# One-core adaptive-layernorm block: the small products of a batch in another order over the steps

## What was changed

The tables give other steps: v moves from step 4 to 2, the turn of the weighed values from 2 to 4, the turn back from 3 to 6 and the output product from 6 to 7, with the copies of ScalarE and the work of VectorE that belong to them; the bank's waits follow the new order. ScalarE copies the output after it has modulated. In the opening, the third batch's q and k are computed in eight pieces between the scores of the first pass, VectorE turns them after the first batch's maxima, and GpSimd does constants and gates before the split of the maxima and the third batch's parts after it. The load of the last eight batches of x is halved and moved into the first iterations, and the dense layers' weights are loaded by ScalarE's queue in the opening. TensorE's loop over iterations begins one batch later.

```diff
--- before.py
+++ after.py
@@ -35,17 +35,16 @@
-PE_AT = dict(qk=0, values=(3, 5, 7), last_values=1, turn_y=2, turn_y_back=3, v=4, turn_max=5, out=6, gates=3)
-ACT_AT = dict(copy_ot=1, copy_yt=3, copy_v=4, copy_mt=5, copy_o=6, modulate=7)
-DVE_AT = dict(turn=0, statistics=5, y=2, rows=2)
+PE_AT = dict(qk=0, values=(3, 5, 7), last_values=1, v=2, turn_y=4, turn_max=5, turn_y_back=6, out=7, gates=3)
+ACT_AT = dict(copy_ot=1, copy_v=2, copy_mt=5, copy_yt=6, modulate=7, copy_o=7, gates=3)
+DVE_AT = dict(turn=0, statistics=6, y=4, rows=2)
 LAST = BATCHES - 1
 SIGNS, NARROW, WIDE = 9, LAST - 2, LAST - 1
 GATES_DONE = 7
-WEIGHTS_AT = (4, 5, 6)
 GATE_PIECES = [0, 2, 8, BATCHES]
 STATISTICS_AT = {0: (LAST - 4, 5), 1: (LAST - 3, 5), 2: (LAST, 3)}
-TURN_AT = {0: (LAST - 2, 4), 1: (LAST, 0)}
+TURN_AT = {0: (LAST - 2, 3), 1: (LAST, 0)}
 HIGH_AT = {0: (LAST - 2, 5), 1: (LAST, 1)}
...
@@ -381,17 +375,19 @@
                     load_gates(b.known)
-                if b.known in WEIGHTS_AT:
-                    load_weights(WEIGHTS_AT.index(b.known))
+                if b.known < 2:
+                    load_x(4 + b.known)
             whole_stack(Batch(0, 0))
             whole_stack(Batch(0, 1))
-            load_x(4)
-            whole_stack(Batch(0, 2))
+            load_turned(Batch(0, FIRST_X))
             max_rows(Batch(0, 0))
-            load_turned(Batch(0, FIRST_X))
+            third = Batch(0, 2)
+            stack(third, part1, 0)
             store_rows(Batch(0, FIRST_X))
+            stack(third, part2, 1)
             spread_rows(Batch(0, FIRST_X))
+            stack(third, part3, 2)
             sp.wait_ge(norow_set, 1)
...
@@ -468,6 +464,8 @@
                 first_part(b)
+                if rows is not None:
+                    normalising_rows(rows)
                 wait(pool, sum_ready, b.count(1, 1))
@@ -625,14 +623,12 @@
             rotate_and_split(Batch(0, 1))
-            rotate_and_split(Batch(0, 2))
+            for r in range(RING):
+                constants(r)
+            gates()
             split_max(Batch(0, 0))
-            constants(0)
-            normalising_rows(Batch(0, FIRST_X))
-            for r in range(1, RING):
-                constants(r)
             pool.memset(NOROW[:, :], 0.0).then_inc(norow_set, 1)
-            gates()
+            rotate_and_split(Batch(0, 2), Batch(0, FIRST_X))
             iteration(Batch(0, 0))
@@ -732,9 +728,7 @@
                             copy_yt(tail)
-                        if s == ACT_AT["copy_o"]:
-                            copy_o(tail)
-                    elif s == ACT_AT["copy_yt"]:
+                    elif s == ACT_AT["gates"]:
                         copy_gates()
@@ -742,6 +736,8 @@
                         modulate(ahead)
+                    if tail.exists() and s == ACT_AT["copy_o"]:
+                        copy_o(tail)
                     for g in TURN_AT:
@@ -813,8 +809,11 @@
             row_ones(2)
+            row_ones(3)
+            act.dma_start(U0[:, :, :], k0.rearrange("(s p) n -> p s n", s=2)).then_inc(ffn_loaded, 16)
+            act.dma_start(U1[:, :, :], k1.rearrange("(s p) n -> p s n", s=BLOCKS)).then_inc(ffn_loaded, 16)
+            act.dma_start(U2[:, :, :], k2.rearrange("(s p) n -> p s n", s=BLOCKS)).then_inc(ffn_loaded, 16)
             copy_v(Batch(0, 2))
-            row_ones(3)
             modulate(Batch(0, 3))
...
@@ -929,6 +928,9 @@
                     if ahead.exists() and s == DVE_AT["statistics"]:
+                        if b.known is None and b.k == 2:
+                            dve.wait_ge(x_loaded[4], 16)
+                            dve.wait_ge(x_loaded[5], 16)
                         statistics(ahead)
@@ -1079,15 +1081,12 @@
                 maxima(first, j)
-                if j == 1:
-                    turn_q(third)
-                    turn_k(third)
+            turn_q(third)
+            turn_k(third)
             for j in range(LEAD):
                 maxima(second, j)
                 if j == 0:
                     measure(Batch(0, FIRST_X))
-            for n in range(5):
-                dve.wait_ge(x_loaded[n], 16)
             dve.wait_ge(meanvar_set, 1)
@@ -1141,9 +1140,24 @@
+            def project_piece(b, which, w, ready, free, free_at, piece):
+
+                if piece == 0:
+                    wait(pe, hT_ready, b.count(1, 1))
+                    wait(pe, free, free_at)
+                bank, s, t = projection_bank(b, which), piece // TILES, piece % TILES
+                at = s * SEQ + t * LANES
+                ins = pe.matmul(bank[:, at:at + LANES], w[:, s, :], HT[:, t * LANES:(t + 1) * LANES], start=True, stop=True)
+                if piece == 2 * TILES - 1:
+                    ins.then_inc(ready, 1)
+
             def project_qk(b):
                 wait(pe, hT_ready, b.count(1, 1))
+                if b.known is not None and b.known <= PROLOGUE + 1:
+                    pe.wait_ge(mT_copied, b.known - PROLOGUE + 1)
+                else:
+                    wait(pe, o_copied, b.count(1, -4))
                 for a, w in enumerate((WQ, WK)):
@@ -1151,10 +1165,8 @@
                     wait(pe, v_copied, b.known)
-                elif b.known == PROLOGUE:
-                    pe.wait_ge(grows_copied, 1)
                 else:
-                    wait(pe, yT_copied, b.count(1, -PROLOGUE))
+                    wait(pe, turned_k, b.count(1, 1))
                 bank = projection_bank(b, "v")
@@ -1192,12 +1204,10 @@
                     pe.wait_ge(eyeb_set, 1)
-                elif b.plus(2).exists():
-                    wait(pe, v_copied, b.count(1, 3))
+                elif b.known == 1:
+                    pe.wait_ge(grows_copied, 1)
                 else:
-                    wait(pe, yT_copied, b.count(1, -1))
-                if b.known == TURN_AT[0][0] + 1:
-                    pe.wait_ge(f_hT, 1)
+                    wait(pe, y_normed, b.count(1, -1))
                 for t in range(TILES):
@@ -1226,11 +1236,12 @@
                 if b.plus(4).exists():
-                    wait(pe, turned_k, b.count(1, 5))
+                    wait(pe, v_copied, b.count(1, 5))
                 else:
                     wait(pe, o_copied, b.count(1, 0))
-                if b.known == TURN_AT[1][0] - 1:
-                    pe.wait_ge(f_hT, 2)
+                for g in TURN_AT:
+                    if b.known == TURN_AT[g][0] - 1:
+                        pe.wait_ge(f_hT, g + 1)
                 for t in range(TILES):
@@ -1239,6 +1250,8 @@
                 wait(pe, y_normed, b.count(1, 1))
+                if b.plus(2).exists():
+                    wait(pe, mT_copied, b.count(1, 3))
                 for t in range(TILES):
@@ -1247,8 +1260,6 @@
                 wait(pe, yT_copied, b.count(1, 1))
-                if b.plus(2).exists():
-                    wait(pe, mT_copied, b.count(1, 3))
                 for t in range(TILES):
...
@@ -1291,7 +1302,7 @@
                     if (b.known, s) == TURN_AT[0]:
-                        pe.wait_ge(yT_copied, LAST - 2)
+                        pe.wait_ge(o_copied, LAST - 3)
                         f_turn(0)
@@ -1372,22 +1383,23 @@
-            for n in range(PROLOGUE):
-                b = Batch(0, n)
+            first, second, third, fourth = (Batch(0, n) for n in range(4))
+            for b in (first, second):
                 turn_x(b)
-                if n == 0:
+                if b.known == 0:
                     pe.wait_ge(mod_loaded, 32)
                     pe.wait_ge(silu_step, 3)
                     modulation((0, 1))
                     pe.wait_ge(wqk_loaded, 32)
-                project(b, "q", WQ, q_ready, turned_q, n)
-                project(b, "k", WK, k_ready, turned_k, n)
-                if n == 0:
+                project(b, "q", WQ, q_ready, turned_q, b.known)
+                project(b, "k", WK, k_ready, turned_k, b.known)
+                if b.known == 0:
                     pe.wait_ge(wv_loaded, 16)
                 project_v(b)
-                if n == 1:
-                    pe.wait_ge(gates_loaded, 32)
-                    modulation((2, 3, 4, 5))
+            pe.wait_ge(gates_loaded, 32)
+            modulation((2, 3, 4, 5))
+            turn_x(third)
+
             def first_pass(n, pairs):
@@ -1396,19 +1408,26 @@
             pe.wait_ge(mod_copied, 1)
-            first_pass(0, range(1, 3))
-            turn_x(Batch(0, PROLOGUE))
-            first_pass(0, range(3, STEPS))
+            for j in range(1, STEPS):
+                first_pass(0, range(j, j + 1))
+                if j <= 2 * TILES:
+                    project_piece(third, "q", WQ, q_ready, turned_q, 2, j - 1)
+                for piece in {5: (0, 1), 6: (2,), 7: (3,)}.get(j, ()):
+                    project_piece(third, "k", WK, k_ready, turned_k, 2, piece)
+            project_v(third)
+            turn_x(fourth)
             first_pass(1, range(0, 2))
-            turn_max(Batch(0, 0))
+            turn_max(first)
```

(19 more changed lines are left out.)

## The computation

```python
mod = (silu(c) @ wmod).reshape(16, 6, 1, -1)
sa, ca, ga, sb, cb, gb = (mod[:, j] for j in range(6))
ga, gb = (sign(g) * maximum(abs(g), 0.25) for g in (ga, gb))
h = layernorm(x) * (1 + ca) + sa
q, k, v = rope(h @ wq.T), rope(h @ wk.T), h @ wv.T        # 16 heads of 8
att = softmax(q @ k.T / sqrt(8))
x = x + ga * ((att @ v) @ wo.T)
h = layernorm(x) * (1 + cb) + sb
h = concatenate([h, -h])                                  # weights are +1 / -1
h = s2 * ((2 * relu(s1 * ((2 * relu(s0 * (h @ k0))) @ k1))) @ k2)
x = x + gb * h
```

## The kernel as it stood

| | before |
|---|---|
| time, median of 3 (lowest to highest) | 350.34 us (348.88 to 351.63) |
| the profiled execution's own time | 350.57 us |
| its span in the trace | 348.8 us |
| TensorE busy | 316.6 us (91%) |
| VectorE busy | 267.5 us (77%) |
| ScalarE busy | 225.6 us (65%) |
| GpSimd busy | 200.6 us (58%) |
| mean granted clock of TensorE | 0.966 of full |

### One profiled run, no edit

The page is one execution under the profiler, slowest core; times in us unless marked ns, Lnnn a source line. Parts: engine busy times, 40 slices in busy tenths (PEclk is TensorE's granted clock), DMA queues, the critical chain, the costliest instruction groups (busy, mean ns, idle before and its releaser), DMA issues.

```text
span 348.8 us, 8613 instructions
## 1 busy us (share of the span) xinstructions
PE 316.6 (91%) x2849; PEld 197.6 (57%) x2849; DVE 267.5 (77%) x448; ACT 225.6 (65%) x450; POOL 200.6 (58%) x318
## 2 busy tenths in 40 slices
PE   2864799999989999999999999799989999999994
PEld 2641355555555555555555555345567888888882
DVE  3869989989979989989979988665356677667442
ACT  3260487887877887888888888577535455464531
POOL 4668796876977977888976698851122033113100
PEclk9986599999999999999999999899999999999998
DMA  7459245646455555645444422000000000000000
GB/s 191 133 131 231 65 119 129 165 132 184 124 114 138 153 128 123 148 114 131 116 115 95 113 62 65 9 9 1 2 0 32 30 0 30 30 7 23 30 32 31
DMA packets 45006, 30.37 MB, mean 87 GB/s; under 512 B 6048, under 2 KB 42928, under 8 KB 44976
## 3 DMA queue, kind: packets, MB, share of 16 engines
q1 hardware_dynamic: 44528, 29.71, 33.4%
q10 hardware_dynamic: 448, 0.27, 0.3%
HBM read 9.84 MB, written 2.30 MB: 35 GB/s over the span
## 4 chain that ended last, share of the span: by engine, by line
PE 70%; DVE 7%; issue 6%; DMA 6%; ACT 5%; POOL 3%; SPq 0%; ACTq 0%; DVEq 0%; POOLq 0%
PE OT L1220 14%; PE S L1186 11%; PE S L1340 8%; PE S L1339 8%; PE S L1174 5%; DVE NMAX L908 4%; DMA ST<-MROW 4%; PE P L1148 3%; PE P L1237 2%; PE P L1161 2%; ACT PT L701 2%; PE S L1141 2%; PE P L1349 2%; ACT OTS L706 2%; PE P L1350 2%
## 5 line engine op out<-in xcount | busy, mean ns | idle before, releaser
L908 DVE TENSOR_REDUCE NMAX<-S 128x4 f32<-128x1024 f32 x128 | 153.1, 1216 | 21.2 <-PE S L1174 19.5
L701 ACT ACTIVATE PT<-S 128x512 f32<-128x512 f32 x256 | 139.6, 599 | 26.0 <-PE S L1186 23.8
L1186 PE MATMUL S<-ST 64*128 64x256 bf16 x512 | 85.6, 277 | 5.8 <-DMA ST<-MROW 3.6
L1174 PE MATMUL S<-ST 64*128 64x256 bf16 x512 | 76.0, 283 | 7.3 <-DVE NMAX L908 7.2
L1220 PE MATMUL OT<-PT,VS 128*32 128x256 f32 x1024 | 69.0, 387 | 0.2 <-ACT PT L701 0.2
L999 DVE SCALAR_TENSOR_TENSOR LO<-S,HI 128x512 fp32r<-128x512 f32 x64 | 41.9, 687 | 31.3 <-ACT HI L764 30.4
L1186 PEld LDWEIGHTS S<-ST 64*128 64x128 bf16 x512 | 33.5, 95 | 42.4 <-ACT PT L701 23.6
L764 ACT ACTIVATE HI<-S 128x512 fp32r<-128x512 f32 x56 | 30.8, 605 | 33.0 <-PE S L1340 31.0
L1339 PE MATMUL S<-HI,W 128*128 128x512 f32 x128 | 51.6, 403 | 0.4 <-DVE LO L999 0.4
L1340 PE MATMUL S<-LO,W 128*128 128x512 f32 x128 | 50.7, 396 | 0.0
L1174 PEld LDWEIGHTS S<-ST 64*128 64x128 bf16 x512 | 35.6, 96 | 14.5 <-DVE NMAX L908 9.9
(11 more groups left out here) (131 smaller groups left out, 462.8 us busy)
## 6 DMA issues: line engine op xcount, KB each, us to landing
ST<-QKP SPq DMA_DIRECT2D x94, 128.0 KB, 2.6
SWAPPED<-TURNED SPq DMA_DIRECT2D x52, 64.0 KB, 2.0
LNB<-ln_rows SPq DMA_DIRECT2D x12, 256.0 KB, 3.2
out<-OUT SPq DMA_DIRECT2D x8, 256.0 KB, 2.1
XT<-in_x_t SPq DMA_DIRECT2D x12, 128.0 KB, 2.2
X<-in_x SPq DMA_DIRECT2D x1, 1024.0 KB, 7.1
ST<-MROW SPq DMA_DIRECT2D x16, 64.0 KB, 2.2
ST<-NOROW SPq DMA_DIRECT2D x12, 64.0 KB, 2.4
```

The source lines that it names most:

```text
L701: act.activation(PT[:, h % (2 * QUAD), :, :], S2[h % 2][:, :, :], ACT.Exp).then_inc(exp_ready, 1)
L908: dve.tensor_reduce(NMAX[:, b.pair, :, :, j].rearrange("p t a -> p a t"), S1[j % 2][:, :, :, :], AX.X, ALU.max, negate=True).then_inc(max_ ...
L1174: ins = pe.matmul(S1[j % 2][:, a, t, :], rows[:, 0, t * LANES:(t + 1) * LANES], rows[:, 1, :], start=True, stop=True)
L1186: ins = pe.matmul(S2[h % 2][:, t, :], rows[:, 1, t * LANES:(t + 1) * LANES], rows[:, 0, :], start=True, stop=True)
```

## Measured

The edit cost 2.0% of the run time.

| | before | after |
|---|---|---|
| median (lowest to highest) | 349.68 us (348.88 to 351.63) | 356.85 us (355.75 to 358.0) |
| the profiled execution's own time | 350.57 us | 355.75 us |
| its span in the trace | 348.8 us | 353.9 us |
| TensorE busy | 316.6 us | 325.4 us |

The ratio is 1.0197, with a 95% interval of 1.0136 to 1.0257: the change costs 7 us, between 4.8 and 9.0. VectorE's work is the same (267.8 us busy after, 267.5 before).

A forecast was written before the change was run, and what follows sets the result against it. The prediction took VectorE and TensorE, handing each other work, to bound the repeated part. From 350.3 us it took 6.3 us for the steps and 2 us for the opening, giving 342 us, range 335.5 to 350.5 us.

The forecast's parts named there:

- Taking away two waits of TensorE gives 0.85 us a batch: Repeated batches: waits for the weighed values' copy (4.2 us) and VectorE's normalisation (3.7 us) go, 7.9 us over 9.3 batches.
- The output product fills a hole before the new batch: Repeated batches, batch boundary: the output product takes the place where TensorE awaits the maxima's rows; no separate size given.
- 0.45 us less: Repeated batches: gain left after about half is taken away for q and k's wait; 6.3 us over 14 batches.
- The opening gives 2 us: Opening: third batch's q and k products and turns leave the places ahead of first scores and maxima; 2 us of 4.9.
- Its first half: Opening: q and k products (3.67 us) leave the place before first scores, turns (0.59 + 0.60 us) that between first maxima.
- GpSimd's constants and gates: Opening: now ahead of the split of the first maxima, they give back part of the gain, leaving 2 us of 4.9.
- The way to a slower time that was named: Batch boundary: output, copy and next q and k chain, holding VectorE's turn; 0.4 us a batch over 14; slower: chance 0.11.

## Review

### Why the prediction was wrong

The prediction was 342 us, 335.5 to 350.5 us, with a chance of 0.74 for faster; the kernel took 356.85 us instead of 349.68, 2.0% more.

**The main cause is a part that the prediction did not price: the loads of x.** The change moves 1 MB of x out of the opening, as two halves of 512 KB into the first two iterations, directly ahead of small transfers in the same in-order list. Put back, with all else as changed, the kernel took 351.96 us, 0.67% above before instead of 1.97%, so the loads account for about 4.5 of 7 us, and the steps and the opening together for the 2.3 us that are left (1.2 to 3.5); moved alone in the kernel before they cost 3.4 us (2.0 to 4.8). In the trace of the changed kernel GpSimd waits 3.0 us for the transfer that swaps halves of q and k for their rotation, SyncE's list of transfers falls behind, a batch later the rows of the maxima go out 1.9 us after they were ready, and TensorE stands for 1.8 us and then computes at 0.53 of its clock for 3 us: one batch of 16.55 us instead of 12.83. With the same halves behind the rows of the maxima in the list the kernel took 352.86 us, 3.4 us less than as changed, so most of it is the place and not the volume. The prediction read only TensorE's, VectorE's and the opening's part of the change, and put every transfer at nothing.

**Taking away two waits of TensorE gives 0.85 us a batch.** Wrong in size. The two waits, of the first turn of the weighed values for their copy and of the turn back for VectorE's normalisation, both went, to nothing, but of a batch's eight steps the two that held them became only 0.37 us shorter (step 2 by 0.10, step 3 by 0.27). The 0.85 us were waits of the weight loads, which run beside the matmuls; the matmuls themselves had waited 1.6 us in nine batches for the copy, 0.17 us a batch, and not at all for the normalisation. Most of what step 3 gained is the turn back itself, 0.44 us of matmuls, which moved to step 6. A removed wait is worth what its step gets shorter.

**The output product fills a hole before the new batch.** This is the step of the prediction that turned the gain of a batch into a loss. In the repeated batches the hole was not there: in the kernel before, over 120 us, TensorE's matmuls waited for the rows of the maxima once, for 0.7 us, and its weight loads twice, for 0.8 us. Only in the last batches, behind 184 us, was there more of it, 1.7 us. So in step 7, behind a weighing of values of 1.07 us, the product counts in full: step 7 grew from 1.71 to 2.45 us. Step 6, which it left, shrank by 0.09 us only: the turn back (0.41 us) came into the product's place (0.68 us), and ScalarE's two exponentials (1.08 us) nearly fill a step of 1.16 us by themselves. The quiet batch went from 12.76 to 13.04 us, where 0.45 us less was predicted. With half of the product left out step 7 took 2.23 us and the batch 0.22 us less, so nothing hides it there. The steps alone in the kernel before took 354.30 us, 1.3% more (0.5 to 2.1). Whether they give something back in the last batches is not shown. The changed kernel was 7.4 us late at the last turn of q and k on VectorE (202.7 against 195.3 us) and 5.1 us at the end of the span, so its end was 2.3 us shorter; but with the loads alone moved and with the new opening alone, both with the old steps, the end was 3.2 and 2.8 us shorter, too.

**The opening gives 2 us.** Wrong: alone it gave nothing (350.54 us, ratio 1.0027, 0.9990 to 1.0064). Its first half held: the first maxima are split at 31.44 us instead of 33.03. But in the changed kernel the third batch, whose turns and parts now come behind that, has its stack when the first iteration already waits for it: TensorE waits 1.1 us with its matmuls and 1.4 us with its weight loads for it, and that iteration takes 14.63 us instead of 12.38, with the granted clock at 0.54 to 0.61 from 47 to 51 us, behind the wait. GpSimd's constants and gates, which the prediction named as what gives the gain back, were done at 29.5 us, ahead of the last maxima, and cost nothing.

**The way to a slower time that was named, about 356 us, has nearly the right time for another reason.** It was a chain of output, copy and next q and k across the batch's boundary. In 120 us q and k waited 0.2 us for that copy. The boundary did get longer, but by the product itself, and most of the loss came from the loads. That the figure was near is luck.

On the place of the loads, the Trainium skill, page DMA: Bandwidth & Descriptors, section Queues, rings and completion order, says that on each DMA engine the descriptors are consumed in ring order; the trace fits with that, in that four swapped transfers issued from 70.20 us on reached GpSimd only at 77.24 us, behind 384 KB of gates and 512 KB of x, while a median swapped transfer takes 2.0 us in the whole profile. The trace alone does not tell this from transfers that share the rate. On the clock, the Trainium skill, page TensorE: Matmul & The Clock Gate, section Part 1: The HAM clock gate (the "warmup" mystery), has two levels, 1.2 and 2.4 GHz; the 0.53 of full in those 3 us is a stretch at the lower of them (0.50 from 95.5 to 98.5 us), and the 7 us before the wait, at 1.00, are at the upper.

What stays open: the three parts, taken singly, sum to 3.4 + 4.5 + 1.0 = 8.9 us with wide intervals, against 7 together; how they overlap was not settled. The 4.5 us of the steps stand on four runs, and with x back in the opening the steps and the opening together cost only 2.3 us.

### What to carry to other kernels

Read the whole diff for transfers, too: a large load that leaves the opening and enters an in-order list ahead of small, awaited transfers can cost more than any step of an engine, and what counts is who waits for the transfer behind it. When work moves between steps, price each step as the longest of its engines: leaving a step that another engine nearly fills gave 0.09 us here, entering one that TensorE filled cost 0.74. Before counting on a hole or on a wait, see in the waits how often it is there, and whether it is the matmuls that wait or only the weight loads.

### What the runs showed of the hardware

A wait of TensorE can cost nearly twice its length, but need not. In the changed kernel, after 1.82 us of waiting, the granted clock was 0.53 for the next 3 us, and q and k took 2.28 us instead of 1.29; the two steps at that place took 3.3 us more than in a quiet batch. The same was seen with the loads moved alone, where the clock was 0.50 between 80 and 83 us after TensorE had been busy for 1.18 of 3 us. But with the new opening alone, after 1.54 us of waiting, it stayed at 1.00: q and k took 0.70 + 0.59 us, and that batch was 1.6 us longer than a quiet one, about the wait itself. Why the clock fell in two of these cases and not in the third stays open.
